# Second layer of experts 8 to 13 as three fp32r products with tokens on the columns, summed on GpSimd and turned back; the second router one expert forward

## The edit

The second layer of experts 8 to 13 (experts 0 to 5 on batch 1) is made of three fp32r products of 256 columns each per chunk of 128 hidden rows, with the weights W2 as the stationary side and the tokens on the columns. GpSimd splits W2 of six experts into a rounded part and a rest during the steps of batch 0; for each expert GpSimd rounds `hid` and DVE subtracts to get the rest. As tokens now lie on the columns, the token's weight is no longer one scalar per partition: the turned weights of batch 1 are gathered by a transfer into one row of 8 x 256 on one partition, and GpSimd broadcasts this row to all partitions. DVE multiplies each expert's bank by its row into `term`, GpSimd adds the terms into `total`, and ahead of expert 15 PE turns `total` back and DVE adds it to `xr`. The second router moves one expert forward (logits after step 5 instead of 6, turned weights after step 7 instead of 8, biases after step 8 instead of 9), and the ring of `hid` halves goes from 8 to 4. Experts 0 to 7, 14 and 15 keep the fp32 form.

```diff
-    NQK, NP, NPT, NHID, NW, NS = 3, 4, 4, 8, 4, 3
+    NQK, NP, NPT, NHID, NW, NS = 3, 4, 4, 4, 4, 3
+    SPLIT = range(E, NE - 2)
...
+        wide = probsT[:, :, :, :].rearrange("p n t s -> p (n t) s")
+        row = oT[0:1, 0:E]
+        term = sb("term", [P, 2, S])
+        total = sb("total", [P, S])
...
+            sp.wait_ge(wgtT_ready, B)
+            sp.dma_start(row[:, :, :], wgtT[:, S:T]).then_inc(gathered, 16)
...
+            def split_second(m):
+                e = SPLIT[m] - E
+                pool.wait_ge(ld_w2[e], 16)
...
+                nc.gpsimd.tensor_copy(w2hi[:, m], w2[:, e]).then_inc(w2hi_ready, 1)
+                pool.wait_ge(w2hi_ready, m + 1)
+                nc.gpsimd.tensor_tensor(w2lo[:, m], w2[:, e], w2hi[:, m].bitcast(F32), ALU.subtract).then_inc(w2lo_ready, 1)
+
+            def round_hidden(n, half):
+                k = 2 * SPLIT.index(n) + half
+                pool.wait_ge(h_ready, 2 * n + half + 1)
...
+                if k >= 4:
+                    pool.wait_ge(eo_psum, n - 1)
+                nc.gpsimd.tensor_copy(hid_hi[:, k % 4], hid[:, (2 * n + half) % NHID]).then_inc(hid_hi_ready, 1)
+
+            def add_term(n):
+                m = SPLIT.index(n)
+                pool.wait_ge(term_ready, m + 1)
...
+                nc.gpsimd.tensor_tensor(total[:, :], total[:, :], term[:, m % 2], ALU.add).then_inc(term_added, 1)
+
+            def spread_weights():
+                pool.wait_ge(gathered, 16)
+                nc.gpsimd.partition_broadcast(wide[:, :, :].rearrange("p e s -> p (e s)"),
+                                              row[:, :, :].rearrange("p e s -> p (e s)")).then_inc(wide_ready, 1)
+
             root(4)
+            split_second(0)
+            split_second(1)
             offset_exponential(2)
...
             sigmoid(3)
+            split_second(2)
             root(5)
+            for m in range(3, len(SPLIT)):
+                split_second(m)
+            for n in SPLIT[0:2]:
+                round_hidden(n, 0)
+                round_hidden(n, 1)
+            spread_weights()
+            for n in SPLIT[1:]:
+                if n + 1 in SPLIT:
+                    round_hidden(n + 1, 0)
+                    round_hidden(n + 1, 1)
+                add_term(n)
...
+            def expert_out_split(n):
+                m = SPLIT.index(n)
+                pe.wait_ge(w2lo_ready, m + 1)
+                if m < 2:
+                    pe.wait_ge(summed, QT * (n - 1))
+                else:
+                    pe.wait_ge(term_ready, m - 1)
+                for c in range(HC):
+                    pe.wait_ge(hid_lo_ready, 2 * m + c // 2 + 1)
+                    k = (2 * m + c // 2) % 4
+                    dst = bank_expert[n % 2][:, 0:S]
+                    nc.tensor.matmul(dst, w2hi[:, m, c], hid_hi[:, k, c % 2], start=(c == 0), stop=False)
+                    nc.tensor.matmul(dst, w2hi[:, m, c], hid_lo[:, k, c % 2], start=False, stop=False)
+                    last = nc.tensor.matmul(dst, w2lo[:, m, c], hid_hi[:, k, c % 2], start=False, stop=(c == HC - 1))
+                last.then_inc(eo_psum, 1)
...
-                expert_out(n)
+                if n == NE - 1:
+                    turn_total()
+                if n in SPLIT:
+                    expert_out_split(n)
+                else:
+                    expert_out(n)
...
-                if n == 6:
+                if n == 5:
                     logits(1)
+                if n == 7:
+                    turn_weights(1)
                 if n == 8:
-                    turn_weights(1)
-                if n == 9:
                     biases(1)
...
+            def rest_hidden(n, half):
+                k = 2 * SPLIT.index(n) + half
+                dve.wait_ge(hid_hi_ready, k + 1)
+                nc.vector.tensor_tensor(hid_lo[:, k % 4], hid[:, (2 * n + half) % NHID], hid_hi[:, k % 4].bitcast(F32),
+                                        ALU.subtract).then_inc(hid_lo_ready, 1)
+
+            def weight_split(n):
+                m = SPLIT.index(n)
+                dve.wait_ge(eo_psum, n + 1)
+                if m == 0:
+                    dve.wait_ge(wide_ready, 1)
+                if m > 2:
+                    dve.wait_ge(term_added, m - 2)
+                nc.vector.tensor_tensor(term[:, m % 2] if m else total[:, :], bank_expert[n % 2][:, 0:S], wide[:, n - E],
+                                        ALU.mult).then_inc(term_ready, 1)
...
-            for n in range(NE):
+            for n in range(E - 1):
                 weight_expert(n)
...
                 if n == 5:
                     split_x3(1)
+                    router_shift(1)
                 if n == 6:
-                    router_shift(1)
-                if n == 7:
                     router_weights(1)
-                if n == 8:
-                    copy_wgtT(1)
-                if n == 8:
-                    add_biases(1, E + BIASED)
-
+            copy_wgtT(1)
+            for n in SPLIT:
+                rest_hidden(n, 0)
+                rest_hidden(n, 1)
+                if n == SPLIT[0]:
+                    weight_expert(n - 1)
+                    add_biases(1, 0)
+                else:
+                    weight_split(n - 1)
+            weight_split(SPLIT[-1])
+            add_total()
+            weight_expert(NE - 2)
+            weight_expert(NE - 1)
```

More of the change, by code:

```diff
@@ L52, in decoder_layer @@
         ctxT = sb("ctxT", [P, B, K])
-        wqkv = sb("wqkv", [P, 3, H * N])
         wo = sb("wo", [P, PAIRS, D])
@@ L57, in decoder_layer @@
         w1raw = sb("w1raw", [P, NW, HID])
+        w2hi = sb("w2hi", [P, len(SPLIT), HC, D], F32R)
         w1hi = sb("w1hi", [P, E, HID], F32R)
@@ L77, in decoder_layer @@
         v = sb("v", [P, TT, H * N])
-        qk = sb("qk", [P, NQK, 2 * S])
         nmax = sb("nmax", [P, UNITS, QT])
@@ L81, in decoder_layer @@
         rden = sb("rden", [P, UNITS, QT])
-        probs = sb("probs", [P, NP, QT, S])
         probsT = sb("probsT", [P, NPT, QT, S])
@@ L114, in decoder_layer @@
         hid = sb("hid", [P, NHID, 2, S])
+        with nc.sbuf_tensor("wqkv", [P, 3, H * N], F32) as wqkv, nc.sbuf_tensor("qk", [P, NQK, 2 * S], F32) as qk,                 nc.sbuf_tensor("probs", [P, NP, QT, S], F32) as probs:
+            pass
+        w2lo = sb("w2lo", [P, len(SPLIT), HC, D], F32R)
+        hid_hi = sb("hid_hi", [P, 4, 2, S], F32R)
+        hid_lo = sb("hid_lo", [P, 4, 2, S], F32R)
+        wide = probsT[:, :, :, :].rearrange("p n t s -> p (n t) s")
+        row = oT[0:1, 0:E]
+        term = sb("term", [P, 2, S])
+        total = sb("total", [P, S])
         bank = [stack.enter_context(nc.psum_tensor(f"bank{n}", [P, 512], F32)) for n in range(8)]
@@ L209, in decoder_layer @@
         h_ready = sem("h_ready")
+        hid_hi_ready = sem("hid_hi_ready")
+        hid_lo_ready = sem("hid_lo_ready")
+        w2hi_ready = sem("w2hi_ready")
+        w2lo_ready = sem("w2lo_ready")
+        gathered = sem("gathered")
+        wide_ready = sem("wide_ready")
+        term_ready = sem("term_ready")
+        term_added = sem("term_added")
+        total_turned = sem("total_turned")
+        total_added = sem("total_added")
         eo_psum = sem("eo_psum")
@@ L224, in decoder_layer @@
         VPIECES = [(0, 0), (1, 0), (0, 1), (1, 1), (2, 0), (3, 0), (2, 1), (3, 1)]
+        SUMS = [QT * (E - 1), QT * (NE - len(SPLIT) - 1)]
         NORMS = [(0, 0), (0, 1), (1, 0), (2, 0), (1, 1), (2, 1)]
@@ L259, in _ @@
                 sp.dma_start(w2[:, e], W2[e].rearrange("(c p) d -> p c d", p=P)).then_inc(ld_w2[e], 16)
+            sp.wait_ge(wgtT_ready, B)
+            sp.dma_start(row[:, :, :], wgtT[:, S:T]).then_inc(gathered, 16)
             for t in range(TT):
-                sp.wait_ge(summed, QT * (E * (t // QT + 1) - 1) + t % QT + 1)
+                sp.wait_ge(summed, SUMS[t // QT] + t % QT + 1)
                 sp.dma_start(out_t[:, t], xr[:, t]).then_inc(stored, 16)
@@ L353, in _ @@
                     sigmoid(1)
+            def split_second(m):
+                e = SPLIT[m] - E
+                pool.wait_ge(ld_w2[e], 16)
+                if m == 0:
+                    pool.wait_ge(proj_psum, STEPS)
+                    pool.wait_ge(v_psum, len(VPIECES))
+                nc.gpsimd.tensor_copy(w2hi[:, m], w2[:, e]).then_inc(w2hi_ready, 1)
[4 more added lines that the diff above has]
+                pool.wait_ge(h_ready, 2 * n + half + 1)
+                if k == 0:
+                    pool.wait_ge(out_done, 1)
+                if k >= 4:
[4 more added lines that the diff above has]
+                pool.wait_ge(term_ready, m + 1)
+                if m > 1:
+                    pool.wait_ge(term_added, m - 1)
+                else:
+                    pool.wait_ge(term_ready, 1)
+                nc.gpsimd.tensor_tensor(total[:, :], total[:, :], term[:, m % 2], ALU.add).then_inc(term_added, 1)
[3 more added lines that the diff above has]
```

(42 more changed lines are left out.)

## The program it belongs to

```python
logits = xf @ Wr + br                                    # 8 experts a token
thresh = lax.top_k(logits, 2)[0][:, 1:2]
weights = softmax(where(logits >= thresh, logits, -inf))
h = gelu(einsum('td,edh->eth', xf, W1) + b1)             # 128 -> 512
expert_out = einsum('eth,ehd->etd', h, W2) + b2          # 512 -> 128
out = einsum('etd,te->td', expert_out, weights)
x = x + out
```

## The kernel as it stood

| | before |
|---|---|
| time, median of 3 | 160.59 us (160.43 to 160.74) |
| profiled execution, its own time | 160.63 us |
| profiled execution, span of the core | 158.8 us |
| PE busy | 154.0 us (97%) |
| PEld busy | 125.5 us (79%) |
| DVE busy | 87.7 us (55%) |
| ACT busy | 87.4 us (55%) |
| POOL busy | 62.0 us (39%) |
| chain that ended last | PE 93% of the span |
| POOL busy between 126 and 159 us | 0.0 us |
| DVE copy of 128x512 out of PSUM (L853) | 690 ns each |
| DVE subtract to fp32r, 128x256 (L936) | 424 ns each |
| POOL two-input subtract to fp32r, 128x512 (L281) | 1268 ns each |

### Its profile

One profiled execution on the slowest core, in us unless ns is written; L12 is line 12 of the kernel. 1 busy time (PEld: TensorE's weight loads), 2 busy tenths in 40 slices (PEclk: granted clock), 3 DMA queues, 4 the chain that ended last, 5 costly groups with the idle time before them and its releaser, 6 DMA issues.

```text
span 158.8 us, 3245 instructions
## 1 busy us (share of the span) xinstructions
PE 154.0 (97%) x1127; PEld 125.5 (79%) x1127; DVE 87.7 (55%) x268; ACT 87.4 (55%) x246; POOL 62.0 (39%) x110
## 2 busy tenths in 40 slices
PE   6899999999999999999999999999999999999994
PEld 6755666666678777566687988889999999999993
DVE  1478667667774377489777364519644535241113
ACT  3017767655666267866745649485733543435530
POOL 1536977878874264565924400134600100000000
DMA  4999422299000000000000000000000001000001
GB/s 116 232 258 349 109 70 66 42 274 284 5 0 0 4 0 0 0 0 4 2 0 0 4 2 0 4 0 0 0 4 0 0 4 33 0 0 6 0 0 33
DMA packets 15503, 7.57 MB, mean 48 GB/s; under 512 B 7256, under 2 KB 14464, under 8 KB 15488
## 3 DMA queue, kind: packets, MB, share of 16 engines
q1 hardware_dynamic: 15216, 7.24, 17.7%
q10 hardware_dynamic: 272, 0.13, 0.3%
HBM read 7.11 MB, written 0.26 MB: 46 GB/s over the span
## 4 chain that ended last, share of the span: by engine, by line
PE 93%; DMA 2%; DVE 1%; ACT 1%; issue 1%; POOL 0%; ACTq 0%; POOLq 0%
PE bank L712 18%; PE bank L545 11%; PE bank L560 11%; PE bank L574 10%; PE bank L533 8%; PE bank L692 5%; PE bank L694 5%; PE bank L693 5%; PE bank L590 4%; PE bank L515 4%; PE bank L616 2%; PE bank L625 2%; PE bank L648 2%; DMA xr<-x 2%; PE bank L638 1%; PE bank L639 1%
## 5 line engine op out<-in xcount | busy, mean ns | idle before, releaser
L381 ACT ACTIVATE probs<-bank,nmax 128x256 f32<-128x256 f32 x64 | 29.8, 476 | 21.4 <-DVE nmax L862 21.4
L293 POOL TENSOR_SCALAR probs<-probs,rden 128x256 f32<-128x256 f32 x64 | 29.8, 478 | 26.6 <-DVE rden L867 26.6
L431 ACT ACTIVATE hid<-bank,b1s 128x256 f32<-128x256 f32 x64 | 25.1, 476 | 19.0 <-PE bank L694 19.0
L712 PE MATMUL bank<-w,hid 128*128 128x128 f32 x256 | 31.2, 276 | 0.0
L712 PEld LDWEIGHTS bank<-w,hid 128*128 128x128 f32 x256 | 29.9, 192 | 0.7 <-issue 0.5
L862 DVE TENSOR_REDUCE nmax<-bank 128x2 f32<-128x512 f32 x32 | 20.6, 685 | 9.5 <-PE bank L545 9.4
L389 ACT ACTIVATE probsT<-bank 128x512 f32<-128x512 f32 x32 | 19.1, 596 | 10.4 <-PE bank L560 10.4
L1007 DVE SCALAR_TENSOR_TENSOR xr<-bank,wgt,xr 128x128 f32<-128x128 f32 x32 | 9.8, 346 | 21.2 <-PE bank L712 21.1
L560 PEld LDWEIGHTS bank<-ident,probs 128*128 128x128 f32 x128 | 14.5, 142 | 8.1 <-issue 5.8
L560 PE MATMUL bank<-ident,probs 128*128 128x128 f32 x128 | 20.1, 280 | 0.4 <-ACT probsT L389 0.2
L692 PE MATMUL bank<-xThi,w1hi 128*128 128x256 f32 x64 | 19.7, 307 | 0.0
(11 more groups left out here) (98 smaller groups left out, 214.5 us busy)
## 6 DMA issues: line engine op xcount, KB each, us to landing
w1raw<-L_ffn_W SPq DMA_DIRECT2D x8, 256.0 KB, 3.7
w<-L_ffn_W SPq DMA_DIRECT2D x8, 256.0 KB, 5.1
wqkv<-L_attn_w_qkv SPq DMA_DIRECT2D x4, 256.0 KB, 4.7
wqkv<-L_attn_w_qkv SPq DMA_DIRECT2D x4, 128.0 KB, 3.9
ctx_sb<-ctx SPq DMA_DIRECT2D x1, 512.0 KB, 5.1
wo<-L_attn_w_o SPq DMA_DIRECT2D x1, 512.0 KB, 5.9
out<-xr SPq DMA_DIRECT2D x4, 64.0 KB, 1.5
xr<-x ACTq DMA_DIRECT2D x1, 128.0 KB, 3.1
```

Source lines behind the costliest of these rows:

```text
L293: last = nc.gpsimd.tensor_scalar(probs[:, u % NP, t], probs[:, u % NP, t], rden[:, u, t:t + 1], 1.0, ALU.mult, ALU.mult)
L381: last = nc.scalar.activation(probs[:, u % NP, t], bank_scores[u % NS][:, t * S:(t + 1) * S], ACT.Exp, bias=nmax[:, u, t:t + 1], accum_out ...
L431: last = nc.scalar.activation(hid[:, p % NHID, i], bank_hidden[p % 4][:, i * S:(i + 1) * S], ACT.Gelu, bias=b1s[:, c:c + 1])
L712: last = nc.tensor.matmul(expert_bank(n, g)[:, g * P:(g + 1) * P], hid[:, (2 * n + c // 2) % NHID, c % 2, g * P:(g + 1) * P], w2[:, e, c], ...
```

## Timing with the edit

The kernel now needs 9.1% more time.

The kernel after takes 174.95 us (median of 4, 174.4 to 176.2) against 160.51 us before: the ratio is 1.091, 95% interval 1.0881 to 1.0938. That is 14.4 us slower, outside the forecast range of 160.4 to 167.0 us. The profiled execution took 175.22 us, with a span of 173.3 us.

What follows compares the result with a forecast made beforehand. PE was taken to bound the kernel from step 8: 160.59 - 2.4 saved + 0.2 turning back + 2.8 DVE-order waits = 161.2 us; a slow broadcast's 1.5 makes 162.7. Likeliest 163.0 us, range 160.4 to 167.0.

Steps and rivals of the forecast that it cites:

- DVE's order makes PE wait some 1.4 us ahead of expert 8 and again ahead of expert 9: Weight copy and bias addition precede DVE's subtractions for experts 8 and 9; each makes PE wait about 1.4 us.
- the prediction's own rows: Ahead of expert 9: biases take PE 0.71 us, then 0.42 of addition and 0.69 of subtraction, called another 1.4 us.
- The broadcast has no row; it costs 2.5 to 6.3 us, and at the slow bound expert 10 starts 1.5 us later: GpSimd's 2048-element broadcast: 6.3 us by the slowest POOL row; rounding for expert 10 and DVE's first product wait behind it.
- the cheap bound: Price of GpSimd's 2048-element broadcast by the cast: 2.5 us.
- The rule was counted once, for 164.5 us: First call of a freshly loaded GpSimd kernel costs about 6 us more; with it the sum would be near 164.5 us.
- the forecast's 161.2 us with DVE's waits alone: End time before any broadcast delay: 160.59 - 2.4 + 0.2 + 2.8 = 161.2 us.
- PE saves 2.4 us in six experts, as a step falls to 2.76 us: From step 8, 24 fp32r products of 0.115 us replace 3.17 us steps; turning the total back costs PE about 0.2.
- That the kernel became slower was forecast with 0.78: Chances for the whole kernel: slower 0.78, within 0.2% 0.13, faster by over 0.2% 0.09.

## Afterwards

### Why the prediction was wrong

Forecast were 163.0 us, within 160.4 to 167.0; the kernel took 174.95 us, 14.4 us more than before. The main cause is GpSimd's code: the broadcast is not in the set of code that the two-input sums need, so each execution swaps sets twice, and GpSimd stands still for 5.7 and 6.9 us in front of work that PE waits for. The trace has an instruction named MODIFY_POOL_CONFIG at the start of both gaps. With the broadcast replaced by a copy of the same size alone, both instructions and both gaps were gone, and the kernel took 165.48 us instead of 174.95: 9.5 of the 14.4 us.

- *DVE's order makes PE wait some 1.4 us ahead of expert 8 and again ahead of expert 9.* Right, though 1.4 is a little long: behind the biases the prediction's own rows leave 0.42 + 0.69 = 1.11 us from the end of PE's work, and the trace has waits of 1.20 and 1.21 us. The subtraction, estimated at 0.69 us, took 0.68. With the code swaps and the collision with GpSimd's splits (below) away, putting the subtractions first took off 2.55 us.
- *The broadcast has no row; it costs 2.5 to 6.3 us, and at the slow bound expert 10 starts 1.5 us later.* This step failed, though not in the broadcast's own price: that is 2.30 us, just under the cheap bound. What failed is that a price per element was taken for the whole cost. The idle time ahead of it was 5.7 us, more than twice the operation. The prediction named such a rule, from the Trainium skill (GPSIMD Engine Reference, Instruction dispatch): the first call of a freshly loaded kernel costs about 6 us, with no instruction to be seen in the profile. The trace agrees: 5.7 us pass between MODIFY_POOL_CONFIG and the broadcast with no operation of GpSimd between them. The rule was counted once, for 164.5 us, and left out of the likeliest time; the forecast's 161.2 us with DVE's waits alone, and PE's measured wait of 3.43 us ahead of expert 10, add up to about that. The swap back, for the first two-input sum after the broadcast, was not thought of. It kept GpSimd idle for 6.88 us, of which 5.4 us after the sum's input was there, and delayed PE more than the first did, as expert 11 then started 8.7 us after expert 10.
- *PE saves 2.4 us in six experts, as a step falls to 2.76 us.* The price of the products was about right: with every wait removed the steps from expert 9 on took 2.8 to 3.0 us, and the kernel 159.15 us, 1.5 us under before. But the change as written could not have it. With the swaps, the splits and DVE's order mended, the steps from expert 10 on still took 3.42 us, longer than the 3.17 us before, because the rests, the product, the sum and the next rounding follow each other round DVE and GpSimd. Busy times hide this: each engine alone had time to spare. Moving the sums behind the next roundings took off 1.9 us.
- *Not seen: GpSimd holds DVE up.* GpSimd's splits of W2 into a rounded part and a rest, during the steps of batch 0, have no term in the prediction. Beside one of them a DVE scaling of 0.34 us took 1.43 us, and PE waited 0.78 us for it, and 0.96 us at the next layernorm. Started after the scaling instead, the same splits cost 1.9 us less. The Trainium skill (GPSIMD Engine Reference, Specifications) states that GpSimd's SBUF interfaces are shared with VectorE, and that it contends with VectorE's instructions in a 2-port perf mode or with two SBUF inputs. This trace agrees that the two contend, as the scaling ended 0.08 us after GpSimd's 1.27 us subtraction; which of the two kinds the scaling is, no run here shows.
- *Looks like a cause and is not: the half clock.* The granted clock fell to 0.52 and 0.57 of full speed behind the two long waits. With idle matmuls in the waits it stayed at 1.00, and the time was 174.98 us against 174.95.

That the kernel became slower was forecast with 0.78, and the waits that DVE's order makes, forecast at 2.8 us, did cost 2.55. Without the swaps and the collision the kernel took 163.58 us, near the 163.0 forecast, but this is luck: the loop round DVE and GpSimd, which was not foreseen, then stood in for the delay by the broadcast.

The terms, in the order in which they were taken away, are 9.5 us (copy for broadcast), 1.9 (splits after the scaling), 2.55 (DVE's order) and 1.9 (sums behind the roundings), together 15.8 us from 174.95 to 159.15 us; the order matters, as one wait can hide another. Of the kernels in this sum only the one of 174.95 us uses the real token weights, so 159.15 us is an estimate of what the rest of the change can reach, not a time for the whole of it.

### What to carry to other kernels

An operation that a kernel uses once can cost more through the code that it brings in, and puts out, than through its elements: look in the compiled list, and in the engine's own queue in the trace, for what is put ahead of it, and at what stands behind it in the same queue. When work is spread over helpers, follow one item round the queues of all of them, each in its order; a closed loop longer than the main engine's step sets the pace, however idle each helper looks. A helper's idle time is only free if what is put there slows no neighbour: here a 1.27 us subtraction on GpSimd made a 0.34 us scaling on DVE take 1.43 us.

### What the runs showed of the hardware that was not expected

- A swap of GpSimd's code held the engine 5.7 to 6.9 us. Its only record is MODIFY_POOL_CONFIG at the start, 0.01 to 0.11 us long and not counted as busy. Leaving the new set in place did not save the swap back: with the sums moved to DVE, so that GpSimd needed no second set after the broadcast, the first operation behind MODIFY_POOL_CONFIG came at 8.66 us of the execution instead of 1.41 us.
- GpSimd held DVE up: a DVE scaling of 0.34 us took 1.43 us beside a GpSimd subtraction. The other direction shows in the trace, but no run tested it by itself: of two GpSimd roundings of some 0.61 us each, the first took 2.09 us (at 135.79 us) while DVE made two two-input subtractions.
